# Attention in groups of four heads: value products per quad on four column groups, first attention's scores of two pairs in turn

## The edit

The value products are issued for a quad (four heads, one on each group of 32 columns) instead of for a pair, in both attentions. The buffer of weights grows from two pairs to four. In the first attention the scores of a quad's two pairs are issued in turn, product by product, on two row groups and into the two banks of the ring; both decays follow each other on VectorE. In the second attention the scores stay one pair at a time. The core of the diff:

```diff
-                self.p = sb(f"{n}_p", [P, 2, GS, 2, P])
+                self.p = sb(f"{n}_p", [P, 4, GS, 2, P])
...
-            def scores(ch, bank, p):
+            def scores(ch, banks, pairs):
                 for s in range(GS):
+                    for bank, p in zip(banks, pairs):
+                        pe.matmul(bank[:, s * 256:(s + 1) * 256], rows_of(ch.k_hi, p, s), queries_of(ch.qv_hi, p, s),
+                                  start=(s == 0), stop=False, skip_group_check=True)
...
+            def scores_lo(ch, banks, pairs, last):
+                done = {}
                 for s in range(GS):
+                    for bank, p in zip(banks, pairs):
+                        pe.matmul(bank[:, s * 256:(s + 1) * 256], rows_of(ch.k_lo, p, s), queries_of(ch.qv_hi, p, s),
+                                  start=False, stop=False, skip_group_check=True)
+                    for bank, p in zip(banks, pairs):
+                        done[p] = pe.matmul(bank[:, s * 256:(s + 1) * 256], rows_of(ch.k_hi, p, s), queries_of(ch.qv_lo, p, s),
+                                            start=False, stop=last, skip_group_check=True)
+                return done
...
-            def attend(ch, p):
+            def attend(ch, quad):
                 ins = None
                 for s in range(GS):
-                    for par in range(2):
-                        h = 2 * p + par
-                        j, quad = h % 4, h // 4
-                        ins = pe.matmul(ch.o[32 * j:32 * j + 32, quad, s, :], ch.v[:, s, h, :],
-                                        ch.p[:, p % 2, s, par, :], start=True, stop=True, skip_group_check=True,
-                                        tile_position=(0, 32 * j))
+                    for j in range(4):
+                        ins = pe.matmul(ch.o[32 * j:32 * j + 32, quad, s, :], ch.v[:, s, 4 * quad + j, :],
+                                        ch.p[:, 2 * (quad % 2) + j // 2, s, j % 2, :], start=True, stop=True,
+                                        skip_group_check=True, tile_position=(0, 32 * j))
...
                 for p in range(PAIRS):
-                    if ab:
-                        a_score(u, p)
-                    if ab and p > 0:
-                        a_attend(u, p - 1)
+                    if ab and p % 2 == 0:
+                        a_score(u, p // 2)
+                    if ab and p % 2 == 0 and p > 0:
+                        a_attend(u, p // 2 - 1)
...
-                    a_attend(u, PAIRS - 1)
+                    a_attend(u, QUADS - 1)
...
-                    if c and p > 0:
-                        c_attend(j, p - 1)
+                    if c and p > 0 and p % 2 == 0:
+                        c_attend(j, p // 2 - 1)
...
-                if p >= 2:
-                    act.wait_ge(*S["c_pv"].after(j, p - 1))
+                if p >= 4:
+                    act.wait_ge(*S["c_pv"].after(j, p // 2 - 1))
...
-                    if ab:
+                    if ab and p % 2 == 0:
                         a_decay(u, p)
+                        a_decay(u, p + 1)
```

More of the change, by code:

```diff
@@ L226, in build @@
             a_th=1, a_sg=1, a_xb=1, a_qk=2, a_qv_hi=2, a_qv_lo=2, a_k_hi=1, a_k_lo=1,
-            a_pv=PAIRS, a_osb=2, a_sq=2, a_ssq=2, a_y=2, a_gvar=1, a_ghalf=1,
+            a_pv=QUADS, a_osb=2, a_sq=2, a_ssq=2, a_y=2, a_gvar=1, a_ghalf=1,
             a_grstd=NEWTON + 1, a_gsq=NEWTON, a_gprod=NEWTON, a_gsum=NEWTON, a_yg=2, a_y_hi=1,
@@ L234, in build @@
             c_k_hi=1, c_k_lo=1, c_kv=2, c_q_hi=NC, c_q_lo=1, c_qv_hi=2, c_qv_lo=2, c_xb=1,
-            c_part0=NC, c_part1=NC, c_pv=PAIRS, c_osb=2, c_rz=2, c_y_hi=1,
+            c_part0=NC, c_part1=NC, c_pv=QUADS, c_osb=2, c_rz=2, c_y_hi=1,
             d_stats=2, d_aggr=2, d_small=2, d_rstd=1, d_xhat=2, d_x_hi=1,
@@ L411, in queries_of @@
                 return x[32 * (p % 4):32 * (p % 4) + 32, p // 4, s, :, :].rearrange("p a q -> p (a q)")
-            def scores(ch, bank, p):
+            def scores(ch, banks, pairs):
                 for s in range(GS):
-                    pe.matmul(bank[:, s * 256:(s + 1) * 256], rows_of(ch.k_hi, p, s), queries_of(ch.qv_hi, p, s),
-                              start=(s == 0), stop=False, skip_group_check=True)
-            def scores_lo(ch, bank, p, last):
-                for s in range(GS):
[L422 to L426, removed]
@@ L513, in a_k_rot, with a_score, a_attend @@
                 ins.then_inc(r_ab.filled("k_rot"), 1)
[L515 to L519, removed]
+            def a_score(u, quad):
+                pairs = (2 * quad, 2 * quad + 1)
+                banks = [r_ab.bank(f"score{p}") for p in pairs]
+                for p in pairs:
+                    if r_ab.reused(u, f"score{p}"):
+                        pe.wait_ge(*r_ab.free(u, f"score{p}"))
+                if quad == 0:
                     pe.wait_ge(*S["a_qv_hi"].after(u))
                     pe.wait_ge(*S["a_k_hi"].after(u))
-                scores(AB, bank, p)
-                if p == 0:
+                scores(AB, banks, pairs)
+                if quad == 0:
                     pe.wait_ge(*S["a_qv_lo"].after(u))
                     pe.wait_ge(*S["a_k_lo"].after(u))
[L526 to L532, removed]
+                done = scores_lo(AB, banks, pairs, True)
+                for p in pairs:
+                    done[p].then_inc(r_ab.filled(f"score{p}"), 1)
+            def a_attend(u, quad):
+                pe.wait_ge(*r_ab.read(u, f"score{2 * quad}"))
+                pe.wait_ge(*r_ab.read(u, f"score{2 * quad + 1}"))
+                if quad == 0:
                     if later(u):
                         pe.wait_ge(*S["a_osb"].after(u - 1, 1))
-                if p == PAIRS // 2:
+                if quad == QUADS // 2:
                     if later(u):
                         pe.wait_ge(*S["a_osb"].after(u - 1, 2))
-                attend(AB, p).then_inc(S["a_pv"].sem, 1)
+                attend(AB, quad).then_inc(S["a_pv"].sem, 1)
             def a_o_T(u, s):
@@ L677, in c_score @@
                     pe.wait_ge(*S["c_k_hi"].after(j))
-                scores(CD, bank, p)
+                scores(CD, [bank], [p])
                 if p == 0:
@@ L681, in c_score @@
                     pe.wait_ge(*S["c_k_lo"].after(j))
-                scores_lo(CD, bank, p, False)
+                scores_lo(CD, [bank], [p], False)
                 if p == 0:
@@ L688, in c_score, with c_attend @@
                 ins.then_inc(r_cd.filled(f"score{p}"), 1)
-            def c_attend(j, p):
-                pe.wait_ge(*r_cd.read(j, f"score{p}"))
-                if p == 0:
+            def c_attend(j, quad):
+                pe.wait_ge(*r_cd.read(j, f"score{2 * quad}"))
+                pe.wait_ge(*r_cd.read(j, f"score{2 * quad + 1}"))
+                if quad == 0:
                     pe.wait_ge(*r_ab.read(j, "c_v"))
@@ L695, in c_attend @@
                         pe.wait_ge(*S["d_x4"].after(j - 1))
-                if p == PAIRS // 2:
+                if quad == QUADS // 2:
                     if later(j):
                         pe.wait_ge(*S["c_osb"].after(j - 1, 2))
-                attend(CD, p).then_inc(S["c_pv"].sem, 1)
+                attend(CD, quad).then_inc(S["c_pv"].sem, 1)
             def c_o_T(j, s):
@@ L929, in osb @@
             def osb(ch, n, it, half_):
-                act.wait_ge(*S[n + "_pv"].after(it, 4 * half_ + 4))
+                act.wait_ge(*S[n + "_pv"].after(it, 2 * half_ + 2))
                 act.activation(ch.o_sb[half_], ch.o[:, 2 * half_:2 * half_ + 2, :, :].rearrange("p a b c -> p (a b c)"),
@@ L1013, in c_exp @@
                         act.wait_ge(*S["out_done"].after(j - 1))
-                if p >= 2:
-                    act.wait_ge(*S["c_pv"].after(j, p - 1))
+                if p >= 4:
+                    act.wait_ge(*S["c_pv"].after(j, p // 2 - 1))
                 for s in range(GS):
-                    ins = act.activation(flat(CD.p[:, p % 2, s]), bank[:, s * 256:(s + 1) * 256],
+                    ins = act.activation(flat(CD.p[:, p % 4, s]), bank[:, s * 256:(s + 1) * 256],
                                          ACT.Exp, bias=kcols[:, s, 1:2], scale=kcols[:, s, 0:1])
@@ L1211, in a_decay @@
                 dve.wait_ge(*r_ab.full(u, f"score{p}"))
-                if p >= 2:
-                    dve.wait_ge(*S["a_pv"].after(u, p - 1))
-                dve.tensor_tensor(AB.p[:, p % 2].rearrange("k s a q -> k s (a q)"),
+                if p >= 4:
+                    dve.wait_ge(*S["a_pv"].after(u, p // 2 - 1))
+                dve.tensor_tensor(AB.p[:, p % 4].rearrange("k s a q -> k s (a q)"),
                                              bank[:].rearrange("k (s n) -> k s n", s=GS),
@@ L1729 @@
     }
-    nc = bacc.Bacc("TRN2", target_bir_lowering=False, num_devices=1)
+    nc = bacc.Bacc("TRN2", target_bir_lowering=False, num_devices=1, dynamic_dma_scratch_size=4096)
```

## The computation

```python
x = x + retention(LN(x), ctx, ctx)   # 16 heads of 16: sim = (q k^T) * decay_mask; ret = sim v; head norm; * silu gate; out_w
x = x + channel_mix(LN(x))           # token shift, sigmoid receptance, squared relu key
x = x + attention(LN(x), ctx, ctx, mask)  # 16 heads of 16: softmax(q k^T / 4) v; Wo
x = x + swiglu(LN(x))                # 768 hidden
```

## Baseline

| | |
|---|---|
| time, median of 3 (lowest to highest) | 2678.86 us (2677.67 to 2679.11) |
| the profiled execution's span | 2680.0 us |
| TensorE busy, matmuls / weight loads | 96% / 78% |
| VectorE, ScalarE, GpSimd busy | 56%, 39%, 29% |
| mean granted TensorE clock | 0.918 of full |
| TensorE's share of the chain that ended last | 82% |

### One profiled run, no edit

One profiled execution on the slowest core, in us unless ns is written; L12 is line 12 of the kernel. 1 busy time (PEld: TensorE's weight loads), 2 busy tenths in 40 slices (PEclk: granted clock), 3 DMA queues, 4 the chain that ended last, 5 costly groups with the idle time before them and its releaser, 6 DMA issues.

```text
span 2680.0 us, 52308 instructions
## 1 busy us (share of the span) xinstructions
PE 2567.4 (96%) x19074; PEld 2095.0 (78%) x19074; DVE 1509.5 (56%) x3023; ACT 1037.6 (39%) x2107; POOL 777.8 (29%) x1492
## 2 busy tenths in 40 slices
PE   5799999999999999999999999999999999999987
PEld 4677788887778887778887778888778888778865
DVE  5455556555556565556565556566556565556541
ACT  3143434344434343434344333344343344343332
POOL 4232223232233232232233232233232233233221
PEclk8688989999989998989999989999899999899986
DMA  4000000000000000000000000000000000000000
GB/s 136 17 1 13 12 12 7 4 12 12 12 12 12 0 12 12 12 12 12 0 12 12 12 12 12 0 12 12 12 12 12 0 12 12 12 12 12 5 1 8
DMA packets 33549, 34.16 MB, mean 13 GB/s; under 512 B 2192, under 2 KB 33008, under 8 KB 33392
## 3 DMA queue, kind: packets, MB, share of 16 engines
q1 hardware_dynamic: 33520, 33.76, 4.0%
HBM read 25.37 MB, written 8.39 MB: 13 GB/s over the span
## 4 chain that ended last, share of the span: by engine, by line
PE 82%; POOL 7%; issue 6%; DVE 4%; ACT 1%; POOLq 0%; DMA 0%; DVEq 0%; ACTq 0%
PE cd_ring L370 8%; PE ab_ring L386 7%; PE ab_o L435 6%; PE cd_o L435 6%; PE cd_o L653 5%; PE ab_ring L416 4%; PE ab_ring L370 4%; PE cd_ring L377 4%; PE cd_ring L416 4%; PE cd_o L654 3%; PE ab_ring L393 3%; PE cd_o L755 3%; PE cd_ring L686 3%; PE ab_ring L403 3%; PE ab_ring L422 2%
## 5 line engine op out<-in xcount | busy, mean ns | idle before, releaser
L1017 ACT ACTIVATE cd_p<-cd_ring,kcols 128x256 f32<-128x256 f32 x512 | 261.4, 561 | 291.9 <-PE cd_ring L686 288.1
L1606 POOL TENSOR_TENSOR cd_qv_lo<-cd_t,cd_qv_hi 128x256 fp32r<-128x256 f32 x192 | 141.3, 743 | 662.1 <-ACT cd_qv_hi L1031 662.1
L1309 DVE TENSOR_REDUCE mx<-cd_o 128x4 f32<-128x512 f32 x256 | 176.6, 690 | 226.4 <-PE cd_o L654 225.9
L1214 DVE TENSOR_TENSOR ab_p<-ab_ring,decay 128x512 f32<-128x512 f32 x256 | 175.9, 688 | 93.6 <-PE ab_ring L424 89.3
L653 PE MATMUL cd_o<-cd_y,q_hi 32*128 32x256 f32 x512 | 208.9, 408 | 7.4 <-DVE mx L1309 3.4
L1340 DVE SCALAR_TENSOR_TENSOR cd_t<-cd_t,cd_ring 128x256 f32<-128x256 f32 x192 | 80.5, 419 | 224.2 <-ACT cd_t L1024 224.2
L435 PE MATMUL ab_o<-ab_p,ab_v 128*32 128x128 f32 x2048 | 181.6, 304 | 0.6 <-DVE ab_p L1214 0.6
L1550 POOL TENSOR_SCALAR cd_negmean<-cd_mv 128x2 f32<-128x2 f32 x64 | 12.3, 193 | 561.6 <-DVE cd_mv L1153 558.8
L653 PEld LDWEIGHTS cd_o<-cd_y,q_hi 32*128 32x128 f32 x512 | 100.2, 196 | 89.4 <-issue 29.2
L435 PE MATMUL cd_o<-cd_p,cd_v 128*32 128x128 f32 x2048 | 165.5, 307 | 0.1
L931 ACT ACTIVATE ab_qk<-ab_o 128x512 f32<-128x512 f32 x64 | 38.3, 599 | 311.5 <-PE ab_o L435 311.5
(11 more groups left out here) (299 smaller groups left out, 7380.3 us busy)
## 6 DMA issues: line engine op xcount, KB each, us to landing
xin<-in_x SPq DMA_DIRECT2D x32, 256.0 KB, 2.8
cin<-in_ctx SPq DMA_DIRECT2D x32, 256.0 KB, 2.9
out_x<-cd_p SPq DMA_DIRECT2D x32, 256.0 KB, 2.2
decay<-in_decay SPq DMA_DIRECT2D x1, 1024.0 KB, 7.0
bias<-in_bias SPq DMA_DIRECT2D x1, 512.0 KB, 4.0
ab_p<-in_sel SPq DMA_DIRECT2D x1, 512.0 KB, 4.7
cd_p<-in_d_gate SPq DMA_DIRECT2D x2, 256.0 KB, 3.9
cd_t<-in_d_up SPq DMA_DIRECT2D x2, 256.0 KB, 3.6
```

Source lines behind the costliest of these rows:

```text
L1017: ins = act.activation(flat(CD.p[:, p % 2, s]), bank[:, s * 256:(s + 1) * 256], ACT.Exp, bias=kcols[:, s, 1:2], scale=kcols[:, s, 0:1])
L1214: dve.tensor_tensor(AB.p[:, p % 2].rearrange("k s a q -> k s (a q)"), bank[:].rearrange("k (s n) -> k s n", s=GS), decay[:, 2 * p:2 * p + ...
L1309: dve.tensor_reduce(mx[:, p, :, :].rearrange("q s a -> q (s a)"), bank[:].rearrange("q (a k) -> q a k", k=P), AX_X, ALU.max).then_inc(r_ea ...
L1606: pool.tensor_tensor(flat(CD.qv_lo[:, i % 2, 0]), CD.t2[:, half_], raw(flat(CD.qv_hi[:, i % 2, 0])), ALU.subtract).then_inc(S["d_h_lo"].se ...
```

## Timing with the edit

The kernel now needs 1.7% more time.

The changed kernel takes 2721.54 us (median of 4 runs, 2720.0 to 2732.93) against 2678.27 us before: ratio 1.0171, 95% interval 1.0144 to 1.0198. It is 43 us slower.

A forecast was written before the change was run, and what follows sets the result against it. TensorE, busy for 96% of the span, was taken to bound the kernel. Savings of 6.6 us per group less about 2.2 us of new waits gave 4.4 us x 32 = 140 us, so 2540 us, range 2450 to 2635 us.

The forecast's parts named there:

- Value products of four heads for the time of two: Both attentions: four heads take 0.59 us, a pair 0.56; saves 2.1 us per group in the first, 1.6 in the second.
- Scores of two pairs in 1.1 us, if two row groups overlap: First attention's scores: two pairs take an estimated 1.1 us instead of 1.82, saving 2.9 us per group.
- New waits of 2.2 us per group: Scores wanting both banks free, last attends behind two decays, and rough scores' maxima queued behind them take back about 2.2 us.
- The third reason given: On VectorE: the last attends wait for two decays of 0.69 us in a row, part of the 2.2 us.
- A net saving of 4.4 us per group: Whole steady loop: 6.6 us saved less about 2.2 us of new waits, over 32 groups 140 us.
- The clock "can add or remove some 3 us per group either way": TensorE's clock, already at the lower level in some stretches, could shift each group by some 3 us, faster or slower.
- The way to the other side: Row groups don't overlap (saving 3.7 us), two more 6.4 us half-clock stretches per group lose 6 us; about 2750 us; slower 0.09.

The follow-up runs named there:

- run 21: No label: "21 of 30 falls" follows "profiled run", the slowest execution of the changed kernel plus eight products ahead of the first attention's value projection, 2642.61 us.

## Looking back

### Why the prediction was wrong

The forecast was 2540 us, faster; the kernel became slower, 2721.54 us.

The main cause, shown: TensorE's clock. After a wait of 0.69 us for the first attention's gated output it falls to the lower level, as it did before in 24 of 32 groups, but in 29 of 32 groups it now stays there for 23.9 us instead of 6.8 us, through nearly the whole second attention. The stretch from the transposes of that output to the key products took 18.30 us in a group before and 23.28 us after, and the mean granted clock went from 0.918 to 0.826. With six dense products put into that wait and nothing else altered, the fall at it was gone and the changed kernel took 2419.36 us instead of 2721.54.

The sizes fit, as an estimate: in the changed kernel the stretch takes 16.50 us with a short fall and 23.28 us with a long one, 6.8 us more, in 29 groups 197 us. Less some 163 us that the change saves by itself (5.1 us in each of 32 groups), that is 34 us; 43 us were measured.

- **Value products of four heads for the time of two** was right: 0.57 us for a quad, where 0.59 was forecast.
- **Scores of two pairs in 1.1 us, if two row groups overlap** was right and too cautious: 0.90 us, so this part saves 8 x 0.91 - 4 x 0.90 = 3.7 us per group instead of 2.9 (at the full level). The Trainium skill, "TensorE: Matmul & The Clock Gate", section "Why this matters for your kernels", says that products of 32 rows run at once when they lie in different row groups; the trace agrees, with two products in each 0.12 us (start to start).
- **New waits of 2.2 us per group** was right in size: 2.3 us, for the bank that still holds the values and behind the maxima of the rough scores. The third reason given, value products that wait for two decays in a row, hardly came: they wait 0.4 us in the whole run.
- **A net saving of 4.4 us per group** was nearly right in itself: where the wait is filled in both kernels, the change is worth about 5.1 us per group beside the clock, an estimate.
- **The clock "can add or remove some 3 us per group either way"** is the step that failed. The sum put the clock at nothing on balance, and sized it by the falls that the old order had. The falls were taken as they were, but the new order changed their length: the long one alone costs 6.8 us more in each of 29 groups, all to one side.
- **The way to the other side** (row groups that don't overlap, and two more stretches of 6.4 us at half clock per group, 6 us lost, about 2750 us) named the right cause and about its price, at a low chance: slower got 0.09. But it looked for new falls, and what came was one old fall drawn out by 17 us. That 2750 us lies near the measured time is partly luck: row groups do overlap, and its sum leaves out the 2.2 us of new waits.

Why it was drawn out is shown as far as this. The stretch of scores (32 rows) and value products can run through at either level: the same work, 145 records or so, ran at a clock of 1.00 in 13.66 us, and at 0.51 in 23.28 us. It doesn't always keep its level: short falls end inside it, and with eight dense products added far from the wait, six groups fell a second time inside it. With pairs of heads in the second attention no fall at this wait was long in the steady loop, in the kernel before and with the first attention alone changed. With quads the length goes with where the fall comes: with the second attention alone changed, 29 falls at up to 0.37 us after the start of the transposes were short, and the one at 0.43 us was long. In the whole change, the loop came back to the same place in each of 29 groups, 0.53 to 0.67 us after that start, at 81.9 us for a group. The eight dense products (about 1 us more work per group) broke this, and the time fell to 2619.15 us; in the profiled run 21 of 30 falls were short.

Not settled: why the steady loop settles on just that place, why the place decides, and which of the products that moved makes the quads' order more sensitive. With the second attention's first quad moved ahead of the scores of its third pair, the border lay at 0.6 us; it did not go away.

### What to carry to other kernels

Before a saving on TensorE is summed up, ask at which clock the rows ran and what holds the level: a loop that alternates dense and thin stretches can lose more to a fall that lasts longer than it gains in work. Look for the wait in front of each fall, and for what thin work comes behind it; a few products without use in a wait of 0.7 us were worth 302 us here, but only 22 us in the kernel before, whose falls there were short. A change that moves times by a microsecond can move such a fall, so a measured loss is no verdict on the change itself until the clocks of both traces are compared.

### What the hardware showed that I had not expected

- A fall's length jumps: in one program, falls that began 0.50 to 0.59 us after the same instruction lasted 6.8 us, and those at 0.61 to 0.81 us lasted 23.9 us.
- A fall needs no long idle time ahead of it: 0.69 us at one place, and none at another, where the first attention's value products of the kernel before doubled to 0.96 us (1332.52 to 1333.48) and TensorE's timeline shows no wait in the 20 us ahead. Nor does a longer wait have to bring one: the changed kernel waits 1.26 us ahead of its first scores (at 1320.61), among dense products, and the clock doesn't fall there in any group of the steady loop. The Trainium skill, "TensorE: Matmul & The Clock Gate", section "HAM oscillation — how this bites in real kernels", puts such falls down to idle gaps between bursts; the traces here show falls without them.
- More work made the kernel faster twice: by 302 us with six products per group in a wait, by 102 us with eight products in a stretch that was busy anyway.
